# Full cross attention in a stage of its own: scores on halves of the array, Exps over two key tiles

**Trace summary.** How to read it: one execution, slowest core, us unless ns; L and a number is a source line. 1 busy time by engine, 2 the same in 40 slices (tenths; PEclk the granted TensorE clock), 3 DMA queues, 4 the chain that set the end, 5 groups by cost and what they waited for, 6 DMA issues and landing times. The chain is left out here.

```text
span 791.8 us, 15193 instructions; the slowest of 8 cores (780.7 to 791.8 us)
## 1 busy us (share of the span) xinstructions
PE 605.0 (76%) x6057; PEld 371.6 (47%) x6057; DVE 513.1 (65%) x949; ACT 462.9 (58%) x925; POOL 89.4 (11%) x207
## 2 busy tenths in 40 slices
PE   0588839999988888999989885348667667567997
PEld 0455504655464453555565452124454344444766
DVE  2357318687525547778623634999989999699244
ACT  0337406876853644876754554477766676765533
POOL 4104101910001200410000200000000000000010
PEclk9999959999989999999989998558776877689999
DMA  8133580410002163420000065000000000000000
GB/s 234 49 129 63 104 208 2 93 35 2 2 14 103 80 125 125 66 62 2 2 1 1 1 100 175 0 1 2 1 1 1 1 1 1 1 2 1 2 0 7
DMA packets 18072, 35.64 MB, mean 45 GB/s; under 512 B 2316, under 2 KB 13906, under 8 KB 16978
## 3 DMA queue, kind: packets, MB, share of 16 engines
q1 hardware_dynamic: 18002, 34.68, 17.3%
HBM read 26.34 MB, written 8.33 MB: 44 GB/s over the span
## 5 line engine op out<-in xcount | busy, mean ns | idle before, releaser
L1335 DVE TENSOR_REDUCE mpart<-ring 128x1 f32<-128x400 f32 (+2 forms) x352 | 166.6, 527 | 66.6 <-PE ring L1109 65.7
L1283 ACT ACTIVATE prob<-xa_ps 128x512 f32<-128x512 f32 (+1 forms) x256 | 144.1, 595 | 34.2 <-PE xa_ps L1178 32.6
L1109 PE MATMUL ring<-k_st,q_st 128*128 128x400 bf16 (+2 forms) x352 | 91.5, 327 | 16.5 <-ACT q_st L1262 10.2
L1178 PE MATMUL xa_ps<-q_st,k_st 128*128 128x256 bf16 (+1 forms) x512 | 94.3, 276 | 1.8 <-ACT prob L1283 0.9
L2010 ACT ACTIVATE prob<-xa_ps 128x512 f32<-128x512 f32 (+1 forms) x104 | 60.9, 607 | 29.4 <-PE xa_ps L1708 28.6
L1704 PE MATMUL xa_ps<-neg_id,un 128*128 128x128 bf16 (+1 forms) x416 | 49.5, 253 | 36.6 <-ACT prob L2010 36.6
L1927 ACT ACTIVATE un<-s_sb 128x1601 fp8e4<-128x1601 f32 x31 | 47.6, 1536 | 46.5 <-DVE s_sb L2264 46.3
L1189 PE MATMUL xa_ps<-prob,va 128*9 128x128 f32 (+1 forms) x1664 | 66.6, 274 | 0.0
L1262 ACT ACTIVATE q_st<-ring 64x512 bf16<-64x512 f32 x40 | 23.7, 592 | 68.4 <-PE ring L1132 55.8
L1704 PEld LDWEIGHTS xa_ps<-neg_id,un 128*128 128x128 fp8e4 (+1 forms) x416 | 33.5, 115 | 59.1 <-ACT prob L2010 42.9
L2255 DVE MAX8 mpart<-s_sb 128x8 f32<-128x1601 f32 x32 | 56.7, 1815 | 6.1 <-ACT s_sb L1937 6.0
(11 more groups left out here) (369 smaller groups left out, 931.2 us busy)
## 6 DMA issues: line engine op xcount, KB each, us to landing
k_st<-kc_dram SPq DMA_DIRECT2D x24, 300.2 KB, 9.4
table<-in_rope SPq DMA_DIRECT2D x3, 1601.0 KB, 9.2
kc_dram<-k SPq DMA_DIRECT2D x9, 300.0 KB, 4.4
ctx_t<-in_ctxT SPq DMA_DIRECT2D x3, 800.5 KB, 4.7
w<-in_w SPq DMA_DIRECT2D x1, 2048.0 KB, 8.8
w<-in_w SPq DMA_DIRECT2D x1, 1856.0 KB, 7.9
kc_dram<-k SPq DMA_DIRECT2D x9, 200.0 KB, 4.7
w<-in_w SPq DMA_DIRECT2D x1, 1664.0 KB, 8.6
```

The costliest lines, as they stand in the source:

```text
L1109: nc.tensor.matmul(ring_ps[:, r % BANKS, 0:w], p.q_st[:, hf, 2 * t + pl, qt * P:(qt + 1) * P], k_st[:, t, pl, c0:c0 + w], start=True, stop ...
L1178: last = nc.tensor.matmul(out, k_st[:, t, pl, keys], p.q_st[:, :, 2 * t + pl, qt * P:(qt + 1) * P], start=True, stop=True)
L1283: nc.scalar.activation(prob[0:size, s % NPROB, :], x_ps[0:size, s % XBANKS, :], ACT.Exp, scale=HEAD_SCALE).then_inc(g["exp"].sem, 1)
L1335: nc.vector.tensor_reduce(mpart[:, n % 4, row, c:c + 1], ring_ps[:, r % BANKS, 0:chunks[c][1]], AX.X, ALU.max).then_inc(g["red"].sem, 1)
```

**Timings so far.**

| | before |
|---|---|
| median of 3 runs | 795.08 us |
| profiled execution, its own time | 793.63 us |
| span of its slowest core | 791.8 us |
| TensorE busy | 605.0 us (76%) |
| VectorE busy | 513.1 us (65%) |
| ScalarE busy | 462.9 us (58%) |
| GpSimd busy | 89.4 us (11%) |

**Task.**

```python
q_c = q_c.reshape(B, N, NH, hd).transpose(0, 2, 1, 3)
k_c = k_c.reshape(B, S, NH, hd).transpose(0, 2, 1, 3)
v_c = v_c.reshape(B, S, NH, hd).transpose(0, 2, 1, 3)
c_attn_w = jax.nn.softmax(jnp.einsum('bhqd,bhsd->bhqs', q_c, k_c) * scale, axis=-1)
c_attn_out = jnp.einsum('bhqs,bhsd->bhqd', c_attn_w, v_c)
...
top_s, top_i = jax.lax.top_k(scores, TOPK)      # layer 2
```

**Change tried.** The two full cross attentions move from `stage_attention` to a new function, `stage_cross`, with its own plan. The matmuls on the key stack contract the 64 rows of one head, and the two halves alternate. Two key tiles make a step, so a unit has 7 steps instead of 13, and one Exp covers up to 128x1024 scores. The scores of unit 0 and a part of unit 1 come ahead of the first step, the rest in pairs at fixed half steps. The ring has 3 banks instead of 4, the scores less the maximum have 4 banks instead of 2, `prob` has 3 buffers of twice the size instead of 6, and the combine of the heads goes through the ring once for each half of the queries. VectorE copies one half of the first placed queries. `max_parts`, `k_proj`, `v_proj`, `turn_max` and the key split keep their operations; the split is issued one instruction for each step.

```diff
+class CrossPlan:
+    ND = (CT + 1) // 2
+    STEPS = NU * ND
+    PAIRS_AT = (-6, -4, -2, 0, 1, 3, 5, 6)
+    FIRST_AT = {1: (None, None, 0, 2, 3, 5, 7, 8), 2: (10, 11, 12, 14, 15, 17, 18, 20)}
+    TURN_AT = {1: 13}
+    NS = G * len(C_CHUNKS)
+    DVE_READS = ("s", "c")
+    def __init__(self, KSTEP):
+        self.pairs, self.after = {}, {}
+        rest = [("qp", 2), ("qp", 3)]
+        keys = [("k", i) for i in range(4 * KSTEP)] + [("v", i) for i in range(4)]
+        self.ring = []
+        self.prologue = [("qp", 0), ("qp", 1)] + [("s", 0, i) for i in range(self.NS)]
+        self.prologue += [("s", 1, 0), ("s", 1, 1), ("m", 0), ("s", 1, 2), ("s", 1, 3)]
+        half = {}
+        for n in range(1, NU):
+            unit = 2 * self.ND * (n - 1)
+            pairs = self.FIRST_AT.get(n) or [unit + at for at in self.PAIRS_AT]
+            for i, at in enumerate(pairs):
+                if at is not None:
+                    half[at] = [("s", n, 2 * i), ("s", n, 2 * i + 1)]
+            half[self.TURN_AT.get(n, unit + 11)] = [("m", n)]
+        half[2 * (self.ND * NG + 3) + 1] = [("c", 0)]
+        half[2 * (self.STEPS + 2) + 1] = [("c", 1)]
+        for item in rest + keys:
+            half[next(at for at in range(1, 2 * self.STEPS, 2) if at not in half)] = [item]
+        assert len(self.prologue) + sum(len(items) for items in half.values()) == NU * self.NS + NU + NG + len(keys) + NQT
+        for k in range(self.STEPS + 4):
+            self.pairs[k], self.after[k] = half.get(2 * k, []), half.get(2 * k + 1, [])
+        self.order = [self.prologue] + [self.pairs[k] + self.after[k] for k in range(self.STEPS + 4)]
...
+def stage_cross(p, layer):
+    nc = p.nc
+    key_layer = layer + 1
+    key_rope, key_biased = key_layer == 1, key_layer != 1
+    KSTEP = 2 if key_rope else 1
+    plan = CrossPlan(KSTEP)
+    ND, STEPS, NS, ring = plan.ND, plan.STEPS, plan.NS, plan.ring
+    chunks, NCH, BANKS, NPROB = C_CHUNKS, len(C_CHUNKS), 3, 3
+    g = {s: p.sig("at_" + s) for s in (
+        ["ring", "rout", "mx", "red", "m", "x", "exp", "av", "ocopy", "ctx", "tab", "kcp", "kp0", "kp1", "kst0", "kst1",
+         "recip", "mchain", "q0"])}
...
+    def tiles(k):
+        d = k % ND
+        return [j for j in (2 * d, 2 * d + 1) if j < CT]
...
+        prob = p.sb("prob", [P, NPROB, 2, 4 * P], F32, ctx)
...
+        ring_ps = p.ps("ring", [P, BANKS, BANK], ctx)
+        x_ps = p.ps("x_ps", [P, 4, BANK], ctx)
+        av_ps = p.ps("av_ps", [P, 4, P], ctx)
...
+            def ring_free(r):
+                if r >= BANKS:
+                    old = ring[r - BANKS]
+                    s = g["red" if old[0] in plan.DVE_READS else "rout"]
+                    pe.wait_ge(s.sem, s.at(plan.nth[old]))
+                    if old == ("qp", 0):
+                        pe.wait_ge(g["q0"].sem, g["q0"].at(1))
+            def score(r, n, i):
+                qt, t = divmod(n, NG)
+                pl, hf, c = place(i)
+                c0, w = chunks[c]
+                if qt == 0 and i == 0:
+                    pe.wait_ge(g["rout"].sem, g["rout"].at(plan.nth["qp", t]))
+                    if t == 0:
+                        pe.wait_ge(g["q0"].sem, g["q0"].at(1))
+                ring_free(r)
+                rows = slice(HALF * hf, HALF * (hf + 1))
+                nc.tensor.matmul(ring_ps[:, r % BANKS, 0:w], p.q_st[rows, hf, 2 * t + pl, qt * P:(qt + 1) * P], k_st[rows, t, pl, c0:c0 + w],
+                                 start=True, stop=True).then_inc(g["ring"].sem, 1)
...
+            def combine(r, qt):
+                pe.wait_ge(g["ocopy"].sem, g["ocopy"].at(NG * (qt + 1)))
+                ring_free(r)
+                for t in range(NG):
+                    for what in range(2):
+                        last = nc.tensor.matmul(ring_ps[:, r % BANKS, what * P:(what + 1) * P], p.sel[:, what, t, :], o_sb[:, t, qt * P:(qt + 1) * P],
+                                                start=(t, what) == (0, 0), stop=t == NG - 1, skip_group_check=True)
+                last.then_inc(g["ring"].sem, 1)
...
+            def x_scores(k):
+                n = k // ND
+                qt, t = divmod(n, NG)
+                if k % ND == 0:
+                    pe.wait_ge(g["rout"].sem, g["rout"].at(plan.nth["m", n]))
+                if k >= 2:
+                    pe.wait_ge(g["exp"].sem, g["exp"].at(k - 1))
+                for jl, j in enumerate(tiles(k)):
+                    for pl in range(2):
+                        for hf in range(2):
+                            rows = slice(HALF * hf, HALF * (hf + 1))
+                            at = (2 * jl + pl) * P
+                            last = nc.tensor.matmul(x_ps[0:C_SIZES[j], 2 * (k % 2) + hf, at:at + P], k_st[rows, t, pl, j * P:j * P + C_SIZES[j]],
+                                                    p.q_st[rows, hf, 2 * t + pl, qt * P:(qt + 1) * P], start=True, stop=True)
+                last.then_inc(g["x"].sem, 1)
+            def values(k):
+                n = k // ND
+                t = n % NG
+                pe.wait_ge(g["exp"].sem, g["exp"].at(k + 1))
+                if k % ND == 0 and n >= 1:
+                    pe.wait_ge(g["ocopy"].sem, g["ocopy"].at(n))
+                for jl, j in enumerate(tiles(k)):
+                    for head in range(G):
+                        pl, hf = divmod(head, 2)
+                        at = (2 * jl + pl) * P
+                        last = nc.tensor.matmul(av_ps[32 * head:32 * head + VW, n % 4, :], va[0:C_SIZES[j], j, G * t + head, :],
+                                                prob[0:C_SIZES[j], k % NPROB, hf, at:at + P],
+                                                start=j == 0, stop=j == CT - 1, skip_group_check=True)
+                last.then_inc(g["av"].sem, 1)
+            nc.tensor.matmul(av_ps[:].rearrange("p u c -> p (u c)"), p.zero[:, 0:P], p.zero[:], start=True, stop=True)
+            for item in plan.prologue:
+                ring_item(item)
+            for k in range(STEPS + 4):
+                if k < STEPS:
+                    x_scores(k)
+                for item in plan.pairs[k]:
+                    ring_item(item)
+                if 2 <= k < STEPS + 2:
+                    values(k - 2)
+                for item in plan.after[k]:
+                    ring_item(item)
...
+            def queries_out(r, t):
+                act.wait_ge(g["ring"].sem, g["ring"].at(r + 1))
+                for hf in range(1 if t == 0 else 2):
+                    rows = slice(HALF * hf, HALF * (hf + 1))
+                    src = ring_ps[rows, r % BANKS, :].rearrange("p (k c) -> p k c", k=2)
+                    last = nc.scalar.activation(p.q_st[rows, hf, 2 * t:2 * t + 2, :], src, ACT.Copy)
+                last.then_inc(g["rout"].sem, 1)
...
+            def expo(k):
+                js = tiles(k)
+                size = C_SIZES[js[-1]]
+                act.wait_ge(g["x"].sem, g["x"].at(k + 1))
+                if k >= NPROB:
+                    act.wait_ge(g["av"].sem, g["av"].at(k - NPROB + 1))
+                w = 2 * P * len(js)
+                nc.scalar.activation(prob[0:size, k % NPROB, :, 0:w], x_ps[0:size, 2 * (k % 2):2 * (k % 2) + 2, 0:w], ACT.Exp, scale=HEAD_SCALE).then_inc(g["exp"].sem, 1)
+            def sums_out(n):
+                act.wait_ge(g["av"].sem, g["av"].at((n + 1) * ND))
+                nc.scalar.activation(o_sb[:, n % NG, n // NG * P:(n // NG + 1) * P], av_ps[:, n % 4, :], ACT.Copy).then_inc(g["ocopy"].sem, 1)
+            for item in plan.prologue:
+                ring_out(item)
+            for k in range(STEPS + 4):
+                if k > ND and (k - 1) % ND == 0:
+                    sums_out((k - 1) // ND - 1)
+                if k < STEPS:
+                    expo(k)
+                for item in plan.after[k]:
+                    ring_out(item)
...
+            left = [(fn, c, part) for c in range(4) for fn, parts in (((rotate, 3), (split, 4)) if key_rope else ((split, 4),)) for part in range(parts)]
+            for k in range(STEPS + 4):
+                if left and k > plan.step["k", KSTEP * (left[0][1] + 1) - 1]:
+                    fn, c, part = left.pop(0)
+                    fn(c, part)
+            for fn, c, part in left:
+                fn(c, part)
...
+            def reduce(n, i):
+                pl, hf, c = place(i)
+                if i == 0 and n >= 4:
+                    dve.wait_ge(g["mx"].sem, g["mx"].at(n - 3))
+                    dve.wait_ge(g["m"].sem, g["m"].at(n - 3))
+                dve.wait_ge(g["ring"].sem, g["ring"].at(plan.at["s", n, i] + 1))
+                nc.vector.tensor_reduce(mpart[:, n % 4, 2 * hf + pl, c:c + 1], ring_ps[:, plan.at["s", n, i] % BANKS, 0:chunks[c][1]], AX.X, ALU.max).then_inc(g["red"].sem, 1)
+                if i == NS - 1:
+                    dve.wait_ge(g["red"].sem, g["red"].at(plan.nth["s", n, i]))
+                    nc.vector.tensor_reduce(mx[:, n % 4], mpart[:, n % 4], AX.X, ALU.max).then_inc(g["mx"].sem, 1)
```

(242 more changed lines are left out.)

**Outcome.** Faster: a run takes 2.4% less time than it did.

The new kernel takes 774.35 us (median of four runs, 772.58 to 778.46) against 795.1 us before; the ratio of the runs is 0.9756, 95% interval 0.9717 to 0.9795. It is 20.7 us faster, where 35 were forecast.

What follows compares the result with a forecast made beforehand. No engine alone was at its limit before; afterwards VectorE's pace was to remain, 9.9 us per unit. Per stage 14 + 3 + 1 less 1 us gave 17 to 18 us, 35 for both: 760 us, between 744 and 782.

Steps and rivals of the forecast that it cites:

- The array time that the prediction took: TensorE, cross attention: if halves share the array, two scores and eight small key matmuls save 0.3 to 0.4 of 1.44 us.
- VectorE gains nothing from making the parts of the maxima: Cross stages: VectorE made these parts in this stage before, so no gain comes from there.
- the wider Exps: ScalarE, cross stages: Exps of 1024 columns cut 104 activations to 56 and halve the waits on Exp.
- the pace: Cross-stage units: VectorE's pace remains, 9.9 us per unit against 11.9; seven intervals save 14 us a stage.
- the last unit: End of each cross stage: 13 us from its maximum to the last combine, to be about 3 us shorter.
- the combines at the end: End of each cross stage: the combines gathered there give 1 us back.
- The two query placements that left the prologue: Start of each cross stage: two query placements leave the prologue, saving 1 us.
- The way to a slower kernel that the prediction gave: Cross stages: halves don't overlap and ring waits make a unit 12.7 us, about 807 us in all; slower had chance 0.07.
- The other part of it: Same slower case: with three ring banks each pair's second score waits for a reduce, keys and values queueing behind it.

Runs made afterwards that it cites:

- the run with cheap projections: New kernel with the projections of the next keys and values read as bf16, GpSimd not held off: 769.1 us, ratio 0.9713 to the kernel before.

**Why the prediction was right in its direction and took the gain too large.**

The main cause of the 20.7 us is that the two 64-row halves of TensorE's array work at the same time, so that the matmuls on the keys take about half of its time. With all 128 rows contracted again and everything else kept, the kernel took 787.41 us instead of 774.35, and the two cross stages, which the change had shortened by 17.2 us together, were 14.4 us longer. Eight small matmuls of two key tiles hold TensorE for 0.24 us instead of 0.46 us, and two scores are busy for 0.34 us together, as one is alone, instead of 0.50. The array time that the prediction took for two key tiles and two scores, 0.3 to 0.4 us less, was right: 0.22 us are measured for the small matmuls and 0.16 for the scores. The Trainium skill, "TensorEngine Tiling (Array Packing)", section "Key Properties", says that different tiles of the array can load weights and multiply in parallel; these times agree.

That VectorE gains nothing from making the parts of the maxima, since it made them in this stage before, was right: its busy time is 513.1 us before and 511.4 us after.

That the wider Exps, which were to halve the waits on Exp, bring something was wrong. With each Exp of 1024 columns made as two of 512 the kernel took 775.48 us and the units kept their length. Only the tail of a stage, behind its last maximum, was longer, by 0.4 us.

The step that failed is the pace, the largest term of the sum: a unit was to take VectorE's 9.9 us instead of 11.9, 2.0 us less in each of seven intervals. A unit takes 11.4 us in the first stage and 11.0 us in the second, so seven intervals saved 6.9 and 6.4 us instead of 14. VectorE's pace (16 reduces and the parts of the maxima, 9.1 to 10.1 us by its rows) is seen only in units with nothing beside them, at 9.5 us. Two things that it left out hold the others above it.

The first is side work. The level before, 11.9 us, was a mean that held the projections of the next keys and values and the combines, while the level after was worked out from VectorE's rows without them. They are still in TensorE's list: a value projection holds it for 1.0 us and VectorE is idle for 1.15 us behind it, and the gathered combine of the first half makes its unit 11.3 us against 9.5. With the projections read as bf16 and GpSimd kept from VectorE's short steps a unit came down to 10.4 us and the kernel to 764.7 us. Compared like with like, plain unit to plain unit, the change saved 1.3 us (10.8 to 9.5), not 2.0. The same is seen from the other side: with each maximum taken over half of its scores, 3.3 us less VectorE work in a unit shortened the plain unit at a stage's end by 1.7 us and those in its middle by 0.7 to 1.2.

The second is TensorE's clock. Before the change the granted clock was 1.00 in all seven intervals of a stage. In the new kernel it was 0.50 for 10.1 us behind the first maximum, in the mean of the cores. The first interval took 12.0 and 11.8 us, against 12.2 before, so hardly anything was saved in it; on the cores that had the clock back sooner it took 10.6 to 11.0 us. Together with the second interval, 10.9 us at full clock and up to 12.1 with a part at the lower one, this is about 3 of the 14.6 us that are missing from the 14 intervals (an estimate from the differences between cores; no run holds the clock fixed).

The rest of the sum: the last unit was to save 3 us, and the combines at the end to give 1 back. From the last maximum to the end of the stage 1.56 us were saved, so the net was right to half a microsecond; the last combines take 2.05 us where 0.71 us stood before. The two query placements that left the prologue were to save 1 us; the way to the first maximum is 0.7 us shorter in the second stage and 0.06 us longer in the first. Both terms are small beside the pace.

The way to a slower kernel that the prediction gave, halves that don't overlap, did not come about, since they do. The other part of it, that with three ring banks instead of four the second score of a pair waits for a reduce, is seen in small (0.24 us before one score of the second stage), at a time when VectorE is busy. What the missing fourth bank costs wasn't measured. How many of the 20.7 us the remaining parts of the change bring (fewer steps, the new order, the shorter prologue) is known only as a sum: with 128 rows the new kernel is still 6.3 us faster than the one before beside it (793.74), 2.8 us of them in the two stages. These 6.3 us weren't taken apart further. The measured time lies inside the stated range, 744 to 782 us, because the range was wide, not because the sum was right: its largest term was 28 us for both stages, and 13.4 us came.

**What to carry to other kernels.**

Two matmuls that contract at most 64 rows each, padded with zeros to 128, are worth moving to the two halves of the array when TensorE's list is what the other engines wait for; the gain ends at the latest where the next engine's floor is, here VectorE's 9.5 us for a unit. When a new pace is forecast from one engine's rows, the old pace has to be that of the same plain unit: a mean over the stage holds the side work, and side work that stays in an in-order list goes on costing. A start in which TensorE waits for another engine should be checked for the granted clock behind it: here the clock fell to the lower level there, and the first unit of the stage saved almost nothing (12.2 to 12.0 and 11.8 us). Work for GpSimd that moves to another time should be set against VectorE's chains of short steps: beside a GpSimd product of 1.05 us a cast of four columns took 0.91 us instead of 0.17.

**What the runs showed of the hardware.**

A GpSimd product in SBUF of 1.05 us stretched VectorE's cast of 128x4 from 0.17 to 0.91 us and the product behind it to 0.95 us, while VectorE's reduces out of PSUM beside GpSimd kept their 0.51 us (ten in 5.04 us in the run with cheap projections, with GpSimd at work). The Trainium skill, "SBUF — State Buffer", section "Who interferes with whom", says that VectorE and GpSimd share one pair of ports under an exclusive lock; the trace agrees. The cost lies behind the step: 3.6 us of stretched steps in the first stage filled the ring, TensorE's clock fell behind the stalls (0.50 for 2.5 us after a wait of 1.51 us), and the two took back nearly all that the cheap projections gave there; with GpSimd held off as well the stage was 6.1 us shorter (104.9 to 98.7).

The Exp of 128x1024 lasts 1.02 us alone and 0.95 us in a row (three in 2.85 us in the new kernel), against four of 128x512 in 2.17 us before; the 0.14 us saved for each pair was worth nothing in the units.

TensorE's granted clock was 0.50 for 4.2 us of the second stage before the change and for 14.1 us after it, in the mean of the cores. With the same instructions the first interval took 10.60 us on the core with 0.76 and 12.50 us on the core with 0.54.
